# Weight pieces split inside two graph layers, and a bias row asked for ahead of the expert loads

### Which function is being tuned?

```python
def _rgcn_layer(x, W, self_w, b, src, dst, edge_type, num_nodes):   # twice, relu between
    xW = jnp.einsum('ni,rio->rno', x, W)          # 8 relations
    msg = xW[edge_type, src]                      # 40000 edges, sorted by dst
    agg = jax.ops.segment_sum(msg, dst, num_segments=num_nodes)
    return agg + x @ self_w + b
...
def _gcn_layer(h_in, W, b, src, dst, norm, deg_inv, n):   # three times, relu after each, then a projection
    h = h_in @ W
    agg = jax.ops.segment_sum(h[src] * norm[:, None], dst, num_segments=n)
    return agg + h * deg_inv[:, None] + b
```

```python
h = act(x @ W1[e] + b1[e]); y = h @ W2[e] + b2[e]
```

### What was edited?

The fused aggregation splits 8 units in place of 16, and its step is 10 groups in place of 6. Units 8 to 15 are split in quarters (`PIECE`, 128x512 values, 256 KB) inside the graph layers: 20 pieces in the first layer, one a tile, 12 in the second, none in the third. Two raw buffers and one high buffer take them. SyncE loads piece i + 1 and stores piece i in its turn of tile i, after the strip; ScalarE copies the high half after the tile's own work, when the piece has landed and the stores of the piece before it have too; VectorE subtracts after its own work on the tile. At a layer's end SyncE waits for the stores. The gate's bias row is asked for in `first_split`, ahead of the first expert loads, on a semaphore of its own that is never cleared, and `route` waits for that.

```diff
--- before.py
+++ after.py
@@ -74,7 +74,8 @@
...
 LATESTEP = 11
-UNITSTEP = 6
+UNITSTEP = 10
+PIECE = UNITW // 4
@@ -168,6 +169,7 @@
...
         self.experts_late = ctx.enter_context(nc.semaphore("experts_late"))
+        self.gate_bias_in = ctx.enter_context(nc.semaphore("gate_bias_in"))
@@ -252,6 +254,9 @@
...
             self.rows = self.node_rows[1][:, 0:BACKROWS * D].bitcast(F32)
+            pieces = self.scoped(ctx, "weight_pieces", 3 * PIECE)
+            self.piece_raw = [pieces[:, k * PIECE:(k + 1) * PIECE] for k in range(2)]
+            self.piece_high = pieces[:, 2 * PIECE:3 * PIECE]
@@ -998,7 +1003,7 @@
...
             raw, high = self.late_unit
-            units = list(range(UNITS + LATE // 2, UNITS + LATE)) + list(range(UNITS // 2, UNITS))
+            units = list(range(UNITS + LATE // 2, UNITS + LATE))
@@ -1691,22 +1696,65 @@
...
                                        chunks=chunks, halves=True)
+            piece_high, piece_low = sem("piece_high", "piece_low")
+            piece_in, piece_stored = ([sem(f"{n}{s}") for s in range(2)] for n in ("piece_in", "piece_stored"))
+            first_piece = layer * TILES
+            pieces = max(0, min(TILES, UNITS // 2 * 4 - first_piece))
...
+            def high_piece(act, n):
+                act.wait_ge(piece_in[n % 2], 16 * (n // 2 + 1))
+                if n:
+                    act.wait_ge(piece_stored[(n - 1) % 2], 32 * ((n - 1) // 2 + 1))
+                nc.scalar.activation(self.piece_high.bitcast(F32R), self.piece_raw[n % 2], ACT.Copy).then_inc(piece_high, 1)
+
+            def low_piece(dve, n):
+                dve.wait_ge(piece_high, n + 1)
+                raw = self.piece_raw[n % 2]
+                nc.vector.tensor_tensor(raw.bitcast(F32R), raw, self.piece_high.bitcast(F32R), ALU.subtract).then_inc(piece_low, 1)
...
             def _(sp):
+                def load_piece(n):
+                    u, q = (first_piece + n) // 4, (first_piece + n) % 4
+                    if n >= 2:
+                        sp.wait_ge(piece_stored[n % 2], 32 * (n // 2))
+                    sp.dma_start(self.piece_raw[n % 2], self.a["ffn_units"][UNITS // 2 + u][:, q * PIECE:(q + 1) * PIECE]).then_inc(piece_in[n % 2], 16)
+
+                def store_piece(n):
+                    u, q = (first_piece + n) // 4, (first_piece + n) % 4
+                    w = UNITS // 2 + u
+                    to = self.split_weights[w // 2].rearrange("p (h w q c) -> p h w q c", h=2, w=2, q=4)[:, :, w % 2, q, :]
+                    sp.wait_ge(piece_low, n + 1)
+                    sp.dma_start(to[:, 0, :], self.piece_high).then_inc(piece_stored[n % 2], 16)
+                    sp.dma_start(to[:, 1, :], self.piece_raw[n % 2]).then_inc(piece_stored[n % 2], 16)
+
+                if pieces:
+                    load_piece(0)
                 with self.when(sp, True):
-                    for b in range(STRIPS, TILES if final else TILES + STRIPS):
-                        if b - STRIPS >= begin:
-                            sp.wait_ge(blocks_first, b - STRIPS - begin + 1)
-                            sp.wait_ge(blocks_last, b - STRIPS - begin + 1)
-                        self.load_strip(sp, layer, b)
+                    for i in range(TILES):
+                        b = i + STRIPS
+                        if b < (TILES if final else TILES + STRIPS):
+                            if i >= begin:
+                                sp.wait_ge(blocks_first, i - begin + 1)
+                                sp.wait_ge(blocks_last, i - begin + 1)
+                            self.load_strip(sp, layer, b)
+                        if i + 1 < pieces:
+                            load_piece(i + 1)
+                        if i < pieces:
+                            store_piece(i)
                 with self.when(sp, False):
+                    for n in range(pieces):
+                        if n + 1 < pieces:
+                            load_piece(n + 1)
+                        store_piece(n)
...
                     move.sync(sp)
+                for k in range(2 if pieces else 0):
+                    sp.wait_ge(piece_stored[k], 32 * (pieces // 2))
@@ -1749,9 +1797,13 @@
...
                         turned_high(b)
+                        if b < pieces:
+                            high_piece(act, b)
...
                 with self.when(act, False):
+                    for n in range(pieces):
+                        high_piece(act, n)
@@ -1805,8 +1857,12 @@
...
                         turned_low(b)
+                        if b < pieces:
+                            low_piece(dve, b)
...
                 with self.when(dve, False):
+                    for n in range(pieces):
+                        low_piece(dve, n)
@@ -1888,7 +1944,12 @@
...
+    def gate_bias(self):
+        at = 11 * TILES * E + 6 * TILES + 4 * E
+        return self.scratch[:, at:at + E]
...
     def first_split(self, eng, m):
+        eng.dma_start(self.gate_bias(), self.spread(self.a[("L0_ffn_bg", "L1_ffn_br")[m]])).then_inc(self.gate_bias_in, 16)
@@ -1915,6 +1976,7 @@
...
         at += 5 * E
+        gb = self.gate_bias()
@@ -1929,8 +1991,8 @@
...
         with self.stage_block() as (block, sem):
-            biased, link, loaded, bias_in, to_exp, exp_done, masked, ranked, numbered, low_ready, unit_done = sem(
-                "biased", "link", "loaded", "bias_in", "to_exp", "exp_done", "masked", "ranked", "numbered", "low_ready", "unit_done")
+            biased, link, bias_in, to_exp, exp_done, masked, ranked, numbered, low_ready, unit_done = sem(
+                "biased", "link", "bias_in", "to_exp", "exp_done", "masked", "ranked", "numbered", "low_ready", "unit_done")
@@ -1940,7 +2002,6 @@
...
             def _(sp):
-                sp.dma_start(gb, self.spread(self.a[("L0_ffn_bg", "L1_ffn_br")[m]])).then_inc(loaded, 16)
@@ -1972,7 +2033,7 @@
...
-                dve.wait_ge(loaded, 16)
+                dve.wait_ge(self.gate_bias_in, 16 * (m + 1))
```

### What did one profiled run look like?

How to read it: one execution, slowest core, us unless ns; L and a number is a source line. 1 busy time by engine, 2 the same in 40 slices (tenths; PEclk the granted TensorE clock), 3 DMA queues, 4 the chain that set the end, 5 groups by cost and what they waited for, 6 DMA issues and landing times. The chain is left out here.

```text
span 2316.3 us, 37123 instructions
## 1 busy us (share of the span) xinstructions
PE 1896.2 (82%) x10428; PEld 1577.3 (68%) x10428; DVE 1207.6 (52%) x2735; ACT 997.4 (43%) x2205; POOL 951.4 (41%) x877
## 2 busy tenths in 40 slices
PE   5994787778957877787389999849989875899997
PEld 3883666666735555555279999848878764799996
DVE  6331222222257888884445555464434566566664
ACT  1555565555555565556023333333434431233332
POOL 0115777777357777777024434220000000333432
PEclk9997899889989999999679999979999975899998
DMA  4895687777658566555533542243333457424252
GB/s 155 343 370 205 206 290 262 249 258 263 254 182 331 193 210 206 194 183 181 203 107 87 166 120 46 29 149 124 103 104 114 149 213 275 121 38 123 45 179 49
DMA packets 116824, 409.97 MB, mean 177 GB/s; under 512 B 19860, under 2 KB 59776, under 8 KB 95104
## 3 DMA queue, kind: packets, MB, share of 16 engines
q1 hardware_dynamic: 43024, 160.45, 18.8%
q0 software_dynamic: 48096, 106.74, 18.1%
q10 hardware_dynamic: 25488, 140.13, 16.1%
HBM read 256.77 MB, written 150.47 MB: 176 GB/s over the span
## 5 line engine op out<-in xcount | busy, mean ns | idle before, releaser
L2170 PE MATMUL ps<-ring,halves 128*128 x3384 | 578.8, 326 | 11.7 <-SPq L2132 4.1
L2170 PEld LDWEIGHTS ps<-ring,halves 128*128 128x128 f32 x3384 | 486.9, 192 | 53.6 <-issue 13.4
L1424 POOL DMA_INDIRECT ring<-tab_rel_next,gidx_relation x313 | 348.0, 1112 | 139.6 <-issue 94.8
L1106 POOL DMA_INDIRECT relation_rest<-tab_rel,gidx_relation x313 | 323.6, 1034 | 105.5 <-issue 94.5
L2279 ACT ACTIVATE x_all<-ps 128x512 f32<-128x512 f32 x188 | 113.1, 602 | 453.1 <-PE ps L2189 453.1
L1181 PE MATMUL ps<-relation_rest,slots 128*128 x784 | 221.4, 432 | 104.7 <-SPq L1021 101.7
L1181 PEld LDWEIGHTS ps<-relation_rest,slots 128*128 128x128 f32 x784 | 163.6, 215 | 149.0 <-issue 122.3
L1832 PE MATMUL ps<-node_rows,blocks 128*128 128x512 f32 (+1 forms) x1200 | 258.2, 366 | 0.3 <-ACT blocks L1722 0.3
L1516 PE MATMUL ps<-ring,slots 128*128 x784 | 201.1, 404 | 66.8 <-SPq L1301 45.6
L1832 PEld LDWEIGHTS ps<-node_rows,blocks 128*128 128x128 f32 x1200 | 202.8, 194 | 31.2 <-ACT blocks L1722 0.8
L1516 PEld LDWEIGHTS ps<-ring,slots 128*128 128x128 f32 x784 | 150.3, 200 | 103.4 <-issue 83.5
(11 more groups left out here) (279 smaller groups left out, 2772.3 us busy)
## 6 DMA issues: line engine op xcount, KB each, us to landing
split_weights<-relation_rest ACTq DMA_DIRECT2D x48, 1024.0 KB, 6.9
ring<-split_weights SPq DMA_DIRECT2D x12, 4096.0 KB, 14.7
slots<-tab_counts SPq DMA_DIRECT2D x40, 640.0 KB, 3.9
relation_rest<-in_ffn_units ACTq DMA_DIRECT2D x24, 1024.0 KB, 6.4
tab_rel<-relation_rest SPq DMA_DIRECT2D x20, 1024.0 KB, 5.7
tab_rel_next<-relation_rest ACTq DMA_DIRECT2D x20, 1024.0 KB, 4.7
ring<-split_weights SPq DMA_DIRECT2D x8, 2048.0 KB, 13.1
split_weights<-ring ACTq DMA_DIRECT2D x16, 1024.0 KB
```

What stands on the lines that cost most here:

```text
L1106: nc.gpsimd.indirect_dma_start(rows[:, s * wide:s * wide + D], None, table, bass.IndirectOffsetOnAxis(ap=gidx[:, t:t + 1], axis=0)).then_i ...
L1424: nc.gpsimd.indirect_dma_start(rows[:, s * D:(s + 1) * D], None, table, bass.IndirectOffsetOnAxis(ap=gidx[:, t:t + 1], axis=0)).then_inc(g ...
L2170: ins = nc.tensor.matmul(to, lhs[left], weights(slot, right, at, n), start=first and (left, right) == (0, 0), stop=last and left == 1)
```

### How long did it take before?

| what | value |
|---|---|
| median of 3 runs | 2316.94 us (2313.93 to 2319.03) |
| the profiled execution, its time | 2318.26 us |
| its span, first to last instruction | 2316.3 us |
| TensorE matmul busy | 1896.2 us (82%) |
| TensorE weight load busy | 1577.3 us (68%) |
| VectorE, ScalarE, GpSimd busy | 1207.6, 997.4, 951.4 us |
| mean granted TensorE clock | 0.913 of full speed |
| moved by DMA | 409.97 MB, mean 177 GB/s |

### What did the forecast say?

GpSimd's gathers were taken to pace the fused aggregation, VectorE's bias-row wait to delay the routings, TensorE to fill the layers. -12.0 - 12.8 - 2.2 + 1.0 = -26.0 us against the 2316.94 us median gave 2291 us, range 2283 to 2302.

### Did it help?

New time over old: 0.9871, so faster.

The changed kernel takes **2288.15 us** (median of 4 runs, 2286.11 to 2291.1) against 2317.99 us (4 runs, 2313.93 to 2323.72) for the kernel before: a ratio of 0.9871, with a 95% interval of 0.9854 to 0.9887, some 30 us faster. The forecast was 2291 us. The profiled execution has a span of 2284.2 us against 2316.3 us, at a mean granted clock of 0.914 against 0.913.

A forecast was written before the change was run, and what follows sets the result against it.

The forecast's parts named there:

- (a): Fused aggregation: eight of sixteen units leave, so fewer subtractions hold up gathers and the tail shortens; -12.0 us (-7 to -18).
- The price for one: Fused aggregation: what one VectorE subtraction meeting a running GpSimd costs its gathers; 1.5 us, bounds 1.0 and 2.3.
- The tail: Fused aggregation's end: the lag from last gather's issue to TensorE's start goes from 4.0 to 2.5 us, saving 1.5 us.
- (b): First routing: bias row asked for ahead of the expert loads, so VectorE starts earlier; -12.8 us (-11.9 to -13.1).
- (c): Second routing: the same early bias row in the second mixture; -2.2 us (-1.8 to -2.6).
- (d): First two graph layers: 32 pieces hide in ScalarE's and VectorE's free time; +1.0 us at the first layer's end.
- L: Graph layers: landing time of a piece's last store, taken as 2.9 us; pieces pace the layers if over 3.9 us.
- A: Rival, fused aggregation: the long gathers are the queue's own, so only the lag's 1.5 us is saved; 2301 us, chance 0.06.
- C: Rival, routings: the bias row is overtaken by the expert loads and both routing gains are lost; 2306 us, chance 0.05.
- B: Rival, graph layers: copies wait for the previous piece's stores, so pieces pace the layers; 95 us more, 2386 us, chance 0.04.
- D: Rival, fused aggregation: each subtraction holds GpSimd for its whole 2.3 us; 2285 us, chance 0.07.

The follow-up runs named there:

- e5: Kernel before, with VectorE subtracting only the first 8 of a unit's 2048 columns in the fused aggregation; 2297.84 us, ratio 0.9915.
- e6: Kernel before, with one unit loaded and none stored in the fused aggregation, all 16 copies and subtractions kept; 2311.57 us, ratio 0.9965.
- e7: Changed kernel with all 32 pieces in the first graph layer, two a tile in its first 16 tiles; 2353.25 us, ratio 1.0136.
- e4: Changed kernel with its 8 units of the fused aggregation at the old step of 6 groups; 2294.27 us, ratio 0.9889.
- e1: Kernel before with only the gate's bias row asked for ahead of the expert loads; 2302.55 us, ratio 0.9936.
- e8: Changed kernel with each unit's subtraction of 2048 columns cut into four of 512 in both aggregations; 2277.67 us, ratio 0.9815.
- e10: Changed kernel with each unit's subtraction cut into two of 128x1024 in both aggregations; 2284.69 us, ratio 0.985.
- e9: Kernel before with the early bias row and each unit's subtraction cut in quarters in both aggregations, all 16 units kept, no pieces; 2282.24 us, ratio 0.9842.
- e2: Changed kernel with the bias row's DMA back in the routing, so the pieces alone; 2306.91 us, ratio 0.9951.

### Why was the prediction right?

By its own steps, each with what it measured in the spans:

- **(a), -12.0 us: -14.3.** The mechanism holds, by e5 and e6. The price for one was right on average (1.53 against 1.5 us) but not for these: 13.4 us went with seven meetings, since the eight that stayed cost only 1.2 us each in this execution. The same aggregation code in e7 has them at 1.5 us each, and its block would make (a) 12.2 us; e4 has 1.76 us each, and 9.7 us. The bounds of 7 to 18 allowed for that; that the surplus of 2.3 us came in the profiled execution is chance as far as these runs tell. The tail gave 0.9 in place of 1.5 us.
- **(b), -12.8: -13.0.** 13.5 us in the block, less 0.5 us for the DMA issued ahead of it. VectorE's wait went to 6.0 us as foretold, and the second half of the expert loads kept its cover: the first mixture's experts take 338.8 us against 338.2.
- **(c), -2.2: -2.5** in the block, as in e1. The 0.4 us set against it for one more DMA to issue did not show: the statistics take 10.25 us with that DMA in e1, as without it before.
- **(d), +1.0: about that at the first layer's end, and nothing in the layers' sum.** Where the first ends, the stretch of the earlier trace rows (4.58 us from VectorE's last work to the next strip load) is now 5.41 us, +0.8; of this 0.4 us is the second layer's first piece being asked for ahead of the strip:

```profile
1648.98 0.48 DVE L1847 SCALAR_TENSOR_TENSOR node_rows<-ps,dinv,node_rows 128x256 fp32r<-128x256 f32 x1 [1.31 <-ACT node_rows L1787]
...
1653.33 0.34 SPq L1725 DMA_DIRECT2D weight_pieces<-in_ffn_units  x1
1654.39 0.32 SPq L702 DMA_DIRECT2D strip<-tab_counts  x1
```

  L was 2.5 in place of 2.9 us. In e8 and e10, which have all the pieces, the three layers together take 326.6 and 326.3 us, and 326.8 in the kernel before, so the pieces' own work costs nothing that the blocks show.
- **Not foreseen at all:** the statistics' +2.3 us and the third layer's +1.8, which the pieces' work alone does not bring (last section), and the second aggregation's -4.6 us. These nearly cancel, so that the sum of -26.0 came out at some -30 us is in part luck: two unforeseen differences of opposite sign, and (a)'s 2.3 us.

Of the rivals, A is excluded by e5 and e6, C by the rows of the routing, and B by the tile, with e7 showing that its mechanism is there once the slack is used. D, a cost of the whole 2.3 us, is excluded as a mean by 1.53, though a single bad placement comes to 2.1 us (the longest gather is 3.05 us against 0.95). The Trainium skill (SBUF — State Buffer, "SBUF: two separate sides") calls the shared port an exclusive lock that the other engine waits out for the whole instruction. The runs agree with the rule, since cutting the instruction frees the gathers, 15 x 1.53 us down to 15 x 0.18 in e9; as a price per instruction it is only an upper bound. By the same section a DMA can't be slowed by a compute operation nor slow it, and for GpSimd's gathers e6 agrees: some 49 MB less traffic in the block (246 down to 139 GB/s over 457 us) left the mean gather at 1038 ns.

### What carries over to other kernels?

Where GpSimd paces a stage with indirect DMAs, look at the gap between mean and median of its instructions and set its outliers beside VectorE's long operations on two SBUF inputs; then cut these to 512 columns before thinking of moving them. That is worth a measurement in each stage: halves gained 6 us in one aggregation here and nothing in the other. Small rows that a chain needs at once go on the queue ahead of large loads: the 4 KB row landed after 2.5 to 3.1 us with nothing ahead of it and after 13.2 us behind 4 MB. Work put into a stage bound by TensorE was free only while the slowest cycle it brought, here with its store's landing, fitted into a tile: it did at one piece and cost 62 us at two.

### What was not expected of the hardware?

**A block with no work added to its chain became 2.3 us longer.** VectorE's first operation in the statistics, in the kernel before and then after, where the block begins at 1886.78 and at 1854.05:

```profile
1886.82 4.34 DVE L624 BATCH_NORM_STATS2 scratch<-x_all 128x6 f32<-128x256 f32 x13 [3.37 <-PEq L199]
```

```profile
1856.33 2.06 DVE L629 BATCH_NORM_STATS2 scratch<-x_all 128x6 f32<-128x256 f32 x6 [6.86 <-DVEq L201]
```

It starts 0.04 us after the barrier before, and 2.28 us after it in the changed kernel, released by its own sequencer. It is so in all four kernels with whole subtractions and pieces (the change, e2, e4, e7: 12.4 to 12.6 us), and in none of the other eight (10.25 us), among them e8 and e10, which have the pieces too and differ only in more VectorE instructions 1000 us earlier. The third layer's end goes with it, in the same four kernels: from VectorE's last operation there to the statistics' start pass 4.8 to 5.0 us, in the other eight 3.7 to 3.9 us, and the layer takes 75.7 to 76.1 us against 73.8 to 75.0. (The 73.8 of the kernel before is the shortest of them, at a granted clock of 0.96 where the others have 0.93 to 0.94; the rest of the third layer's 1.8 us may be that.) So the pieces' work alone does not bring it. Something in where the code lies would fit, but what the sequencer waits for no run shows.

**The second aggregation took 461.8 to 464.2 us in all kernels that split eight units whole before it, and 465.4 to 468.8 us in those that split sixteen or dropped their subtraction or DMAs.** Its gathers' mean goes with it (1098 to 1103 against 1112 to 1116 ns). The obvious suspects are its own eight whole subtractions, which meet gathers as in the fused aggregation, but the traces clear them. Its gathers and another line of VectorE, in the kernel before:

```profile
L1424 POOL DMA_INDIRECT ring<-tab_rel_next,gidx_relation x313 | 348.0, 1112 | 139.6 <-issue 94.8 <-POOLq L199 44.5 <-SPq L1306 0.3
...
L1449 DVE TENSOR_TENSOR ring<-iota,src_in_tile 128x768 f16<-128x768 f32 x80 | 76.6, 958 | 27.8 <-PE ps L1527 15.7 <-issue 11.2 <-DVE scratch L1484 0.8
```

Of its 45 gathers over 1.3 us, 8 overlap a subtraction and 37 one of these 80 compares, which also read two SBUF inputs; in the changed kernel it is 8 and 33. Above 953 ns each, the gathers that meet a subtraction lose 12.1 us in both kernels, and those that meet a compare 24.0 us before and 20.0 after. The same split runs through the kernels with whole subtractions there: 24.0 to 24.8 us where the aggregation is long, 19.8 to 21.4 where it is short, with 11.4 to 12.5 us for the subtractions in all of them. So most of the 4.6 us lies in the compares' meetings with gathers. Why these cost less after eight units than after sixteen no run tells, and it stays open. At 0.25 to 0.30 us a compare they are also the largest cost of this kind that is left in the changed kernel, and no run cut them.
